# A top-3 mixture of 12 experts: mixed tiles of the first products spread over both batches, VectorE's routing work cut into pieces between tiles

**Profile.** How to read it: one execution, slowest core, us unless ns; L and a number is a source line. 1 busy time by engine, 2 the same in 40 slices (tenths; PEclk the granted TensorE clock), 3 DMA queues, 4 the chain that set the end, 5 groups by cost and what they waited for, 6 DMA issues and landing times. The chain is left out here.

```text
span 1117.5 us, 20134 instructions
## 1 busy us (share of the span) xinstructions
PE 1047.1 (94%) x6560; PEld 753.3 (67%) x6560; DVE 664.2 (59%) x1541; ACT 378.0 (34%) x737; POOL 286.4 (26%) x306
## 2 busy tenths in 40 slices
PE   7999999999999999999998999798798999899996
PEld 3788854688999888788863443232236877577785
DVE  3988857776444544677767776767630266633612
ACT  0566644422111221566522333232222222122230
POOL 1221110000112000111013222154533577454431
PEclk8999999999899999999999999899989999999998
DMA  7000050000698000920022444279789999675634
GB/s 226 2 1 0 1 186 1 1 1 1 213 349 295 15 0 0 360 100 0 1 83 83 178 163 171 97 254 349 276 310 389 418 326 341 239 254 151 221 122 165
DMA packets 72057, 177.17 MB, mean 159 GB/s; under 512 B 10605, under 2 KB 31071, under 8 KB 70444
## 3 DMA queue, kind: packets, MB, share of 16 engines
q1 hardware_dynamic: 47362, 102.09, 24.9%
q0 software_dynamic: 20896, 69.75, 18.6%
q10 hardware_dynamic: 3722, 4.33, 1.2%
HBM read 126.06 MB, written 47.97 MB: 156 GB/s over the span
## 5 line engine op out<-in xcount | busy, mean ns | idle before, releaser
L2125 PE MATMUL f_psH<-W,f_xTk 128*128 (+2 forms) x216 | 106.0, 637 | 15.6 <-DVE f_stage L2300 14.6
L2224 ACT ACTIVATE shared<-f_psH 128x512 f32<-128x512 f32 x108 | 63.5, 597 | 153.1 <-PE f_psH L2125 128.4
L2174 PE MATMUL f_psT<-W,sel 128*64 (+2 forms) x432 | 100.5, 387 | 0.5 <-issue 0.5
L2174 PE MATMUL f_psT<-W,f_xg 128*128 (+1 forms) x432 | 97.8, 380 | 1.5 <-DVE shared L2447 1.5
L2125 PE MATMUL f_psH<-W,ctxT 128*128 (+2 forms) x216 | 98.8, 600 | 0.3 <-issue 0.3
L2447 DVE COPY shared<-f_psT 128x256 f32<-128x256 f32 x54 | 22.7, 422 | 125.4 <-PE f_psT L2174 100.0
L1903 POOL DMA_INDIRECT f_xg<-xn_d,f_toks x54 | 57.4, 1064 | 132.0 <-PE f_psT L2105 103.3
L2174 PEld LDWEIGHTS f_psT<-W,f_xg 128*128 128x128 f32 (+1 forms) x432 | 79.2, 188 | 12.2 <-issue 1.7
L2174 PEld LDWEIGHTS f_psT<-W,sel 128*64 128x64 f32 (+2 forms) x432 | 63.9, 153 | 26.8 <-issue 5.1
L2125 PEld LDWEIGHTS f_psH<-W,f_xTk 128*128 128x128 f32 (+2 forms) x216 | 33.5, 165 | 68.6 <-issue 68.6
L1903 POOL DMA_INDIRECT f_temps<-h_d,f_toks x54 | 52.8, 977 | 98.2 <-PE f_psH L2153 68.2
(11 more groups left out here) (338 smaller groups left out, 2246.6 us busy)
## 6 DMA issues: line engine op xcount, KB each, us to landing
p_d<-shared SPq DMA_DIRECT2D x54, 512.0 KB, 2.7
W<-in_f_W1T SPq DMA_DIRECT2D x12, 1024.0 KB, 17.3
W<-in_f_W2T SPq DMA_DIRECT2D x12, 1024.0 KB, 11.7
m_wg<-in_m_Wg SPq DMA_DIRECT2D x16, 512.0 KB, 4.2
m_wu<-in_m_Wu SPq DMA_DIRECT2D x16, 512.0 KB, 5.9
m_wd<-in_m_Wd SPq DMA_DIRECT2D x16, 512.0 KB, 6.2
h_d<-a_W SPq DMA_DIRECT2D x16, 512.0 KB, 6.3
f_g<-p_d SPq DMA_DIRECT2D x8, 384.0 KB, 5.4
```

The lines of the kernel that those rows point to most:

```text
L2125: mm = pe.matmul(psH[at, n % 2, c, :], xTk[n % 2][:, k, at], weights, start=k == 0, stop=k == KD - 1)
L2174: mm = pe.matmul(psT[at, n % 2, 0:D], hT[n % 2][:, k, at], weights, start=k == 0, stop=k == KH - 1)
L2224: act.activation(po[:, n % 2, c * HH:(c + 1) * HH], psH[:, n % 2, c, :], ACT.Copy).then_inc(po_ready, 1)
```

**Old kernel.**

| | before |
|---|---|
| median of 3 runs | 1117.47 us (1114.49 to 1118.03) |
| the profiled execution | 1119.37 us, span 1117.5 us |
| PE busy | 1047.1 us, 94% |
| DVE busy | 664.2 us, 59% |
| ACT busy | 378.0 us, 34% |
| POOL busy | 286.4 us, 26% |
| first products of the top-3 mixture | about 598 to 838 us of the span |

**Reference program.**

```python
x_addr = x_flat @ P_w.T
dw1 = _route_dense(x_addr @ U1.T, K, TAU)      # top 3 of 12 and their softmax
dw2 = _route_dense(x_addr @ U2.T, K, TAU)
dw3 = _route_dense(x_addr @ U3.T, K, TAU)
h = _apply_mixture(x_flat, dw1, W1)            # sum over e of dw1[:, e] * (x @ W1[e].T), 256 -> 1024
h = gelu(h)
y = _apply_mixture(h, dw2, W2)                 # 1024 -> 256
y = y + dw3 @ b2
```

**Change tried.** The mixed tiles of each batch now stand at fixed places among its plain ones, and all tiles of batch 0 come before those of batch 1. VectorE stages copies by a rule on the ring (`stage_section`), picks the top 3 of both batches at once, into the second half of `hot` for the second mixture, takes one exponential and one division instead of two, and does routing, matches and sums at tile numbers given one by one. TensorE's counts and additions, ScalarE's exponential and the sums move to the new numbers; GpSimd waits for batch 1's list at tile 27 instead of 18; SyncE stores a sum before a product instead of after it.

```diff
+                MIXED_AT = (4, 7, 10, 12, 15, 18, 20, 23, 26, 28, 30, 33, 35, 38, 40, 43, 45, 48)
                 def first_order():
-                    out = [(0, i) for i in range(PLAIN)]
-                    behind = 0
-                    for j, i in enumerate(mixed):
-                        out.append((0, i))
-                        if j % 2 and j < MIX:
-                            out.append((1, behind))
-                            behind += 1
-                    for i in mixed:
-                        out += [(1, i), (1, behind)]
-                        behind += 1
-                    out += [(1, i) for i in range(behind, PLAIN)]
+                    out = []
+                    for b in range(B):
+                        plain, parts = iter(range(PLAIN)), iter(mixed)
+                        out += [(b, next(parts if b * TB + i in MIXED_AT else plain)) for i in range(TB)]
...
+                def stage_section(n):
+
+                    last = [uses[j - STAGES] for j, u in enumerate(uses) if not u.second and u.slot == n and j >= STAGES]
+                    return max(0, min(n - 1, max([n - 2] + [u.slot + 1 for u in last])))
...
-                    COUNTS_AT = (1, 11, 21)
-                    ADDS_AT = ((5, 6), (14, 15), (24, 26))
-                    EXP_AT, DWT_AT, BIAS_AT, DIAG_AT = (17, 43), 46, 2, S_MIXED + 2
-                    SUMS_AT, RESULTS_AT = (34, 8), TB + 11
+                    COUNTS_AT = (1, 12, 22)
+                    ADDS_AT = ((6, 9), (16, 19), (27, 30))
+                    EXP_AT, DWT_AT, BIAS_AT, DIAG_AT = 14, 37, 2, S_MIXED + 2
+                    SUMS_AT, RESULTS_AT = (31, 33, 36, 38, 41, 43, 46, 48), TB + 11
                     def sum_at(u):
-                        return SUMS_AT[u // NT] + 2 * (u % NT)
+                        return SUMS_AT[u] if u < NT else NT + 2 * (u % NT)
...
                             for n in range(QUAD, LT):
-                                if n == TB - MIX:
+                                if n == TB:
                                     pool.wait_ge(list_ready, 2)
...
                             dve.wait_ge(z_copied, 1)
-                            pick(dve, one, 0, 0, 1)
-                            choose(dve, one, 1)
+                            pick(dve, one, 0, 0, NT, TT)
+                            choose(dve, one, 0, 1)
                             dve.sem_inc(chosen_ready, 1)
-                            dve.wait_ge(count_mm, 2)
-                            lists(dve, one, psN, 1)
-                            for i in range(NT):
-                                match(0, i)
...
                             sums.turn(0)
-                            for n in range(PLAIN - 1, LT):
-                                if n + 2 < LT:
-                                    stage_first(n + 2)
...
+                            for b in range(B):
+                                dve.wait_ge(xn_stored[b], 16)
+                            for n in range(LT):
+                                for m in FIRST_MIXED:
+                                    if n == (0 if m == FIRST_MIXED[0] else stage_section(m)):
+                                        stage_first(m)
+                                if n == 0:
+                                    pick(dve, one, 1, 1, 0, TT)
+                                if n == 1:
+                                    dve.wait_ge(count_mm, 2)
+                                    lists(dve, one, psN, 0, 1)
+                                    product_rows(dve, one, 1)
+                                if n == 4:
+                                    half_match(0, 0)
+                                if n == 7:
+                                    half_match(0, 1)
+                                if n == 8:
+                                    all_owners(0, 1)
+                                if n == 9:
+                                    pick(dve, one, 2, 0, 0, TT)
+                                    gaps()
+                                if n == 11:
+                                    found(0, 0, 1)
+                                    next_list(0)
+                                if n == 13:
+                                    dve.wait_ge(count_mm, 3)
+                                    lists(dve, one, psN, 1, 0)
+                                if n == 15:
+                                    half_match(1, 0)
+                                if n == 17:
+                                    half_match(1, 1)
+                                if n == 18:
+                                    all_owners(1, 0)
+                                if n == 20:
+                                    found(1, 1, 0)
+                                    next_list(1)
+                                    dve.wait_ge(exp_ready, 1)
+                                    shares()
+                                if n == 23:
+                                    dve.wait_ge(count_mm, 4)
+                                    lists(dve, one, psN, 1, 1)
+                                if n == 25:
+                                    half_match(2, 0)
+                                if n == 28:
+                                    half_match(2, 1)
+                                    all_owners(1, 1)
+                                if n == 32:
+                                    found(2, 1, 1)
+                                if n == 34:
+                                    bias_weights()
                                 for u in range(NT):
                                     if n == sum_at(u):
                                         combine(u)
...
                             for n in range(LT):
-                                store(n)
                                 for u in range(NT):
                                     if n == sum_at(u) + 1:
                                         store_sum(u)
+                                store(n)
```

More of the change, by code:

```diff
@@ L1543, in top3_mixture @@
                 hot = carve(2 * TOP * TT * E1).rearrange("p (h k t e) -> p h k t e", h=2, k=TOP, t=TT)
-                tmp = carve(TOP * NT * E1).rearrange("p (k t e) -> p k t e", k=TOP, t=NT)
+                tmp_flat = carve(TOP * NT * E1)
+                tmp = tmp_flat.rearrange("p (k t e) -> p k t e", k=TOP, t=NT)
+                tmp_rows = tmp_flat.rearrange("p (t e) -> p t e", e=E1)
                 under = carve((E1 + 1) * E1).rearrange("p (a e) -> p a e", e=E1)
@@ L1558, in top3_mixture @@
                 pairi = sb(st, "f_pairi", [P, TB], I32)
-                first = sb(st, "f_first", [P, NT])
+                first = sb(st, "f_first", [P, TT])
                 past = sel[:, 0:PLAIN * E1].rearrange("p (i e) -> p i e", e=E1)
@@ L1594, in batch, with pick @@
                     return b * NT, (b + 1) * NT
-                def pick(dve, one, r, h, b):
-                    lo, hi = batch(b)
-                    z, eq, least = Z[:, r, lo:hi], tmp[:, 0], first[:, :]
+                def pick(dve, one, r, h, lo, hi):
+                    n = hi - lo
+                    z, eq, least = Z[:, r, lo:hi], tmp_rows[:, 0:n], first[:, 0:n]
                     for k in range(TOP):
@@ L1602, in pick, with choose @@
                         one.step(dve.tensor_reduce(top, z, AX.X, ALU.max))
-                        one.step(dve.tensor_tensor(eq, z, over(top, NT), ALU.is_equal))
+                        one.step(dve.tensor_tensor(eq, z, over(top, n), ALU.is_equal))
                         one.step(dve.scalar_tensor_tensor(eq, eq, -float(E1),
-                                                          iota[:, 0:E1].unsqueeze(1).to_broadcast([P, NT, E1]),
+                                                          iota[:, 0:E1].unsqueeze(1).to_broadcast([P, n, E1]),
                                                           ALU.mult, ALU.add))
                         one.step(dve.tensor_reduce(least, eq, AX.X, ALU.min))
-                        one.step(dve.tensor_tensor(hit, eq, over(least, NT), ALU.is_equal))
+                        one.step(dve.tensor_tensor(hit, eq, over(least, n), ALU.is_equal))
                         if k < TOP - 1:
                             one.step(dve.scalar_tensor_tensor(z, hit, -BIG, z, ALU.mult, ALU.add))
-                def choose(dve, one, b):
+                def choose(dve, one, h, b):
                     lo, hi = batch(b)
-                    one.step(dve.tensor_tensor(tmp[:, 1], hot[:, 0, 0, lo:hi], hot[:, 0, 1, lo:hi], ALU.add))
-                    one.step(dve.tensor_tensor(chosen[:, :, :], tmp[:, 1], hot[:, 0, 2, lo:hi], ALU.add))
+                    one.step(dve.tensor_tensor(tmp[:, 1], hot[:, h, 0, lo:hi], hot[:, h, 1, lo:hi], ALU.add))
+                    one.step(dve.tensor_tensor(chosen[:, :, :], tmp[:, 1], hot[:, h, 2, lo:hi], ALU.add))
                 def count(pe, counts, chosen_ready, n):
@@ L1627, in count, with lists @@
                     return mm
-                def lists(dve, one, counts, b):
```

(66 more changed lines are left out.)

**Estimate beforehand.** TensorE was taken to set the pace through the first products, working or waiting for VectorE. Of 24 us idle plus some 5 of clock, about 29, two thirds or 20 us came off 1117.5: 1098 us, range 1088 to 1112.

**After the run.** Faster: a run takes 1.2% less time than it did.

| | before | changed |
|---|---|---|
| median of 4 runs | 1117.75 us (1114.49 to 1118.69) | 1104.88 us (1101.83 to 1105.24) |
| ratio to before | | 0.9884, 95% interval 0.9857 to 0.9911 |
| the profiled execution | 1119.37 us, span 1117.5 us | 1104.65 us, span 1102.8 us |

Run again beside other variants on another chip the changed kernel took 1106.38 us, a ratio of 0.9895 (0.9869 to 0.9921).

A forecast was written before the change was run, and what follows sets the result against it.

The forecast's parts named there:

- the step that the forecast leaned on: First products: mixed tiles moved apart, so each four or twelve copies of 0.43 us hide behind one or two plain tiles.
- VectorE's lateness was TensorE's idle time: First products, 598 to 838 us: TensorE idle 24.0 us, with waits of 14.6 for VectorE's copies and 7.1 for match tables.
- two thirds of 24 us of idle time and 5 of clock: First products: ceiling about 29 us, of which two thirds, 20 us, was taken as the gain; some waits would stay.
- the sums would be eased by standing wider apart: Batch 0's sums, begun three tiles earlier and wider apart, ease the gathers that VectorE waited 13.8 us for.
- the clock costs 4 to 6 us: First products: after gaps the granted clock falls and 32-column groups take 1.05 instead of 0.60 us, another 4 to 6 us.
- The strongest way to the other side: VectorE, waiting in program order, copies late at most of 18 mixed tiles, 1.5 to 2 us each: 1124 us; slower 0.06.

**Why the forecast held, and what it had wrong.**

The forecast was 1098 us, 1088 to 1112, a gain of 20; the gain was 12.9 us, from 1117.75 to 1104.88, ratio 0.9884 (0.9857 to 0.9911). The way and the range were right, but the step that the forecast leaned on, tiles set apart so that copies hide, brought little. That the rest of the change filled the place of that step was luck.

- **That VectorE's lateness was TensorE's idle time: right.** The first products took 231.0 us instead of 243.3, which is nearly the whole gain. TensorE's idle time there fell by 6.9 us and its busy time, for the same matmuls, by 5.4 us (10.6 and 3.2 in a second profile).
- **The main cause: VectorE's routing in pieces and at new places, not the tiles spread.** With the old order of tiles (and the old places of the sums) put back into the changed kernel it took 1108.95 us, ratio 0.9909 (0.9888 to 0.9930), so some 10 of the 12 to 13 us stayed. The traces say which wait went: in both orders TensorE's 7.1 us for match tables are gone, most of it one stop of 4.4 us and three of 0.75 at 703 us, where twelve copies stood ahead of the tables. The kernel before, VectorE's copies, TensorE's stop, and a window around it:

  ```profile
  697.89 4.12 DVE L2300 COPY f_stage<-W 128x512 f32 x12 [2.59 <-PE f_psH L2125]
  703.13 0.32 PE L1718 MATMUL f_psF<-f_temps 128*128 128x56 f16 x3 [4.39 <-DVE f_temps L2284]
  698.00:714.00 16.00, 9.20 (x54) 2.89 (x51) 10.95 (x39) 2.30 (x5) 1.10 (x2) 0.68 0.15 49
  ```

  The granted clock was 0.68 in that window; the changed kernel has 1.00 from 658 to 740 us. That this stop alone makes the 10 us was not shown: the one run meant to isolate it moved the wrong half of the tables and left the stop in place (1118.27 us, no gain).
- **That the mixed tiles, set apart, let the copies hide: the step that failed.** The order of the tiles and the sums' places with it were worth 1.6 to 2.8 us, not clear of nothing. TensorE waited for copies 14.6 us before and 14.6 us after (12.0 in a second profile). Copies did stop waiting for places in the ring (18.1 to 2.7 us), but what they came late for was other work ahead of them in VectorE's program. I took two thirds of 24 us of idle time and 5 of clock, 20 us, as recoverable; 12.3 came back in the stage, and 17.6 us of idle time stayed (14.0 in the second profile).
- **That the sums would be eased by standing wider apart: wrong.** VectorE's wait for gathered rows rose from 13.8 to 26.6 us. Two of the three stops are sums whose rows are late, placed ahead of the copies of tiles 35 and 40. Without batch 0's gathers the kernel took 1091.9 us and TensorE waited 3.4 us for copies. With all gathers kept and six of the eight sums moved so that each but the last stands behind copies, it took 1098.5 us: the order in VectorE's program was at fault.
- **That the clock costs 4 to 6 us: near, and rather too low.** 5.4 us came back in one profile and 3.2 in the other, although the three stops that are left each restart at half clock (matmuls of 1.06 to 1.11 us instead of 0.6). In a version with almost no stop left (sums behind the copies, owners read before the sums, the third router's picks at tile 22; 1095.4 us) the same matmuls were busy 210.9 us instead of 218.8, so by these two traces the clock cost the kernel before some 8 us in this stage.
- **The strongest way to the other side was the right mechanism.** VectorE did wait in program order for gathers between copies. It came at 2 of the 18 mixed tiles, 10.8 us in all, and not at most of them; a third stop, 3.8 us, was the owners and picks ahead of the copies of tile 12.
- **A term that I did not have: the order of SyncE's two stores.** Put back alone it gave 1100.6 us beside 1106.4 for the changed kernel, with intervals that overlap by a little. Without the swap the gain would have been near 18 us (1118.25 - 1100.56), so this term may make up most of the 7 us that the forecast had too much.

What stays open is how the 10 us of the placement divide between the table stop, the fewer and longer picks (43 VectorE instructions fewer, 6.3 us less busy in the stage) and the clock, and whether the spread order is worth more once the sums stand behind the copies: that version was not run with the old order.

**What to carry to other kernels.**

On an engine that serves another in program order, place every step that may wait for a transfer behind the short steps that somebody needs next. Here moving six sums behind the copies gave 6 to 8 us with no work removed, while issuing the transfers earlier only moved the wait to the ring that they fill. Judge a new order by the waits that end late, not by how much work fits between two tiles: moving 5 to 7 us of work out of the way of one stop returned it at later stops (the waits for copies summed to 13.5 us in both cases), and gave no time. With the sums out of the way and the weights' owners read early the same moves were part of versions at 1095 us, 3.5 us under the one with the sums alone; what each part gave there was not separated.

**What the runs showed of the hardware.**

- **The granted clock after a stop is not given by the stop's length.** A stop of 3.77 us at tile 12 was followed by matmuls of 1.11 us in one profile of the changed kernel and of 0.64 us in another; in the kernel before, stops of 4.44 and 3.77 us were followed by 0.61 and 0.64, and one of 4.89 by 1.05. Apart from a few matmuls between (0.74 us at a change), two levels show: 1.05 to 1.11 us at 1.2 GHz and 0.59 to 0.64 at 2.4. The Trainium skill, "TensorE: Matmul & The Clock Gate", Part 1, says that the clock gate has two states, half and full, that activity lifts the throttle, and that it looks at it in a free-running way that does not start with the kernel. The two levels agree, and so do the two outcomes of one stop of 3.77 us; that the look is free-running no run here shows by itself.
- **Reading values into registers costs VectorE some 0.4 to 1.2 us each.** In the changed kernel it stands idle 1.1 to 3.2 us before twelve copies with three reads and 0.4 to 1.2 us before four copies with one. With the reads moved ahead of the sums, where VectorE waits for rows anyway, 4.1 us of issue stand there, the waits for rows fall from 26.6 to 22.3 us, and the kernel took 1102.4 us.
- **A transfer is slow to land when the DMA engines are full.** From 715 to 775 us the gathers of 512 KB landed after these times, with a DMA share of 0.87 to 0.94 in two of the windows:

```profile
DMA to landing us min/median/max: 5.3/8.2/9.8
```

Two transfers that stand in both stretches show the load: from 600 to 700 us, at a DMA share of about 0.45, token gathers landed after a median of 3.7 us and stored products of 512 KB after 2.7; from 715 to 775 us it was 7.3 and 7.0.

The Trainium skill, "DMA: Bandwidth & Descriptors", Anatomy of one DMA, fits a DMA from GpSimd with 2.0 us plus its bytes at 436 GB/s. That would be an estimate of 3.2 us for 512 KB; the trace shows a median of 8.2 us, so the fit does not hold for gathers in this stage, and the measurement decides. No run here has such a gather alone.
